# Chunk-end work of a Mamba and mixture-of-experts kernel moved between the scans of the next chunk

**Trace summary.** The page is one execution under the profiler, slowest core; times in us unless marked ns, Lnnn a source line. Parts: engine busy times, 40 slices in busy tenths (PEclk is TensorE's granted clock), DMA queues, the critical chain, the costliest instruction groups (busy, mean ns, idle before and its releaser), DMA issues.

```text
span 7531.3 us, 62174 instructions
## 1 busy us (share of the span) xinstructions
PE 4919.1 (65%) x12674; PEld 1608.8 (21%) x12674; DVE 5610.7 (74%) x6068; ACT 4143.5 (55%) x7116; POOL 3285.8 (44%) x1636
## 2 busy tenths in 40 slices
PE   3566667666666666676666666666666667666668
PEld 0112222222222222222222222222222222222223
DVE  5777777777777777777777777777777777777783
ACT  4555555555555555565555655555555555555554
POOL 3444444444444444444444444444444444444441
PEclk6688888888888888888888888878888888888889
DMA  5766666666666665666666666666666666666662
GB/s 160 180 160 161 154 170 157 168 156 159 161 162 170 153 160 148 168 169 159 153 155 166 171 162 155 159 168 158 172 160 159 158 166 168 162 156 161 164 170 56
DMA packets 202075, 1200.06 MB, mean 159 GB/s; under 512 B 36273, under 2 KB 37329, under 8 KB 70377
## 3 DMA queue, kind: packets, MB, share of 16 engines
q1 hardware_dynamic: 201704, 1196.90, 62.5%
HBM read 1112.87 MB, written 83.89 MB: 159 GB/s over the span
## 4 chain that ended last, share of the span: by engine, by line
DVE 27%; PE 21%; DMA 18%; issue 16%; ACT 10%; POOL 6%; DVEq 2%; SPq 1%; ACTq 0%; POOLq 0%
DMA dd<-spill 16%; PE ga L393 14%; DVE pa L835 12%; DVE hy L804 4%; POOL dd L986 3%; PE gd L413 2%; PE py L385 2%; POOL za L1006 2%; ACT ge L640 1%; DVE xn_s L904 1%; DVE za L864 1%; ACT ge L643 1%; DVE hc L841 1%; POOL v L1009 1%; SPq L336 1%
## 5 line engine op out<-in xcount | busy, mean ns | idle before, releaser
L986 POOL TENSOR_TENSOR dd<-dd,bs 128x1024 f32<-128x1024 f32 x1024 | 2464.3, 2407 | 3271.5 <-DMA dd<-spill 3270.2
L835 DVE TENSOR_TENSOR_SCAN pa<-pa,state,dd 128x512 f32<-128x512 f32 x2048 | 2584.2, 1277 | 190.1 <-ACT pa L609 166.3
L609 ACT ACTIVATE pa<-dd,small_s 128x512 f32<-128x512 f32 x2048 | 1385.1, 684 | 331.4 <-DMA dd<-spill 286.3
L604 ACT ACTIVATE state<-pa 128x2 f32 (+1 forms) x1024 | 175.2, 171 | 2053.5 <-DVE hy L804 1987.5
L804 DVE TENSOR_TENSOR hy<-pa,cs 128x1024 f32<-128x1024 f32 x1024 | 1247.7, 1218 | 33.2
L413 PE MATMUL gd<-hc,w_s 128*128 128x512 f32 x2048 | 1136.1, 681 | 184.8 <-DVE hc L841 184.5
L393 PE MATMUL ga<-tn_s,w_s 128*128 128x512 f32 x2048 | 1012.4, 630 | 72.4 <-ACT hc L593 48.9
L385 PE MATMUL py<-hy,red_s 128*32 128x512 f32 x4096 | 643.3, 705 | 155.6 <-DVE hy L804 155.6
L413 PEld LDWEIGHTS gd<-hc,w_s 128*128 128x128 f32 x2048 | 428.0, 219 | 856.0 <-issue 608.5
L393 PE MATMUL ga<-sq,mean_s 128*128 128x512 f32 x384 | 270.8, 827 | 462.7 <-ACT sq L637 307.5
L922 DVE SCALAR_TENSOR_TENSOR yg_s<-xcs,small_s,py 128x512 f32<-128x512 f32 x128 | 95.7, 748 | 613.4 <-PE py L385 612.7
(11 more groups left out here) (136 smaller groups left out, 6495.2 us busy)
## 6 DMA issues: line engine op xcount, KB each, us to landing
dd<-spill SPq DMA_DIRECT2D x1024, 768.0 KB, 6.1
dd<-spill SPq DMA_DIRECT2D x1024, 256.0 KB, 7.0
spill<-v SPq DMA_DIRECT2D x128, 512.0 KB
xn_s<-in_x SPq DMA_DIRECT2D x32, 512.0 KB, 11.7
x_s<-in_x SPq DMA_DIRECT2D x32, 512.0 KB, 10.9
out_y<-fin_s SPq DMA_DIRECT2D x64, 256.0 KB, 4.1
w_s<-in_w SPq DMA_DIRECT2D x2, 2048.0 KB
wf_s<-in_wf SPq DMA_DIRECT2D x1, 256.0 KB
```

Of the source, the lines that this page charges most:

```text
L604: f(to, pa[:, 2 * j % 4:2 * j % 4 + 2, T - 1], ACT.Copy).then_inc(sem["saved"], 1)
L609: f(pa[:, u % 4, :], dd[:, u // 2 % SLOTS, u % 2, 0, :], ACT.Exp, scale=col("A", group(u)[2])).then_inc(sem["exp"], 1)
L835: nc.vector.tensor_tensor_scan(pa[:, u % 4, :], pa[:, u % 4, :], dd[:, u // 2 % SLOTS, u % 2, 1, :], state_at(i % PER_IMAGE, n), ALU.mult, ...
L986: tt(at, at, bs[:, c % 2, :].unsqueeze(1).to_broadcast([P, 2, T]), ALU.mult).then_inc(sem["bx"], 1)
```

**Starting point.**

| what | before |
|---|---|
| time, median of 2 runs | 7533.84 us (7528.69 to 7539.0) |
| the profiled execution, its span | 7532.91 us, 7531.3 us |
| VectorE busy | 5610.7 us (74%) |
| TensorE matmul busy | 4919.1 us (65%) |
| ScalarE busy | 4143.5 us (55%) |
| GpSimd busy | 3285.8 us (44%) |
| DMA queue of the kernel | 62.5% of 16 engines, 159 GB/s |
| granted TensorE clock, mean | 0.826 |
| scans: line 835, 2048 of them | 2584.2 us, 1277 ns each |
| weighting: line 812, 256 | 164.2 us, 683 ns each |
| softplus on VectorE: lines 860, 864, 868, 873, 128 each | 558, 999, 946, 672 ns each |

**Reference program.**

```python
def mamba(x, ...):                       # x: one chunk, (Bt, L, 64)
    xc, z = split(x @ W_in.T)            # 128 channels each
    xc = silu(conv4(xc) + b_conv)
    x_dbl = xc @ W_xproj.T
    dt = softplus(x_dbl[..., :RK] @ W_dt.T + b_dt)
    Bm, Cm = x_dbl[..., RK:RK + 16], x_dbl[..., RK + 16:]
    a = exp(dt[..., None] * -exp(A_log))
    bx = dt[..., None] * Bm[:, :, None, :] * xc[..., None]
    h = scan(h = a_t * h + b_t)          # along the 4096 tokens
    y = sum_n(h * Cm) + xc * D_par
    return (y * silu(z)) @ W_outp.T

# conv branch: layernorm, mamba per chunk, layernorm, fc1, gelu, fc2, + skip * xs, W_out, batchnorm, silu
x = x + conv_branch(layernorm_c(x))
t = layernorm_t(tokens(x))               # "tail"
logits = t @ router_w.T
rw, re = top_k(softmax(logits), 2); combine = rw / rw.sum(), scattered to 8 experts
out = t + sum_e combine[:, e] * (gelu(t @ w1[e] + b1[e]) @ w2[e] + b2[e])
x = x + out
```

**Patch.** VectorE's D*x+y of a chunk moves from the chunk's end to unit 1 of the next chunk, and GpSimd's gate product follows it there. Tail scaling moves to unit 0 of chunk 2, the router to units 1 and 2, and top-k is cut into steps before and after the pair products of units 3 to 12. The weighting of the experts 0 to 3, with the matmuls that broadcast their weights, moves to units 3 to 6 of chunk 3. xc moves from unit 0 to the end of unit 1, and what hangs on it (DT, softplus, dt) comes one unit later. The rounding difference of the softplus moves from GpSimd to VectorE, and the maximum is taken in the instruction that adds the logarithm. The three convolution steps stand in unit 10, the exponential ahead of the cap in unit 11 instead of 12; the cap stays in unit 13. TensorE's order at the chunk ends and the order of the two PSUM banks follow.

```diff
-CONV_SLOTS = [10, 10, 11]
+CONV_SLOTS = [10, 10, 10]
+WEIGH_SLOTS = [3, 4, 5, 6]
...
@@ TensorE
+                        if c == 3 and on(1, i) and u + 1 in WEIGH_SLOTS:
+                            e = WEIGH_SLOTS.index(u + 1)
+                            to_dve(2, ("bc", e), [(sele_s[:, e, :], combT[:])])
-                        if late and u == {0: 0, 2: 11}.get(c):
+                        if late and u == {0: 4, 2: 11}.get(c):
...
-                        if on(prep(c), i) and u == 1:
+                        if on(prep(c), i) and u == 2:
                             pe.wait_ge(*after("xc", i, c))
                             to_act(c, "DT", [(wdt_s[:], xcs[:, par, :])])
...
                     if c == 2 and on(1, i):
                         for e in range(2):
                             up(c, e, 0)
                             up(c, e, 1)
-
-                            to_dve(c, ("bc", e), [(sele_s[:, e, :], combT[:])])
                             if e == 0 and on(0, i):
                                 reduce(c, 3)
...
@@ ScalarE
-                        if on(prep_in(c), i) and u == 12:
+                        if on(prep_in(c), i) and u == 11:
                             act.wait_ge(*after("conv", i, (c, KC - 2)))
...
@@ VectorE
-                            if u == 0:
-                                dve.wait_ge(*after("gate", i, (c - 1) % CH, back=1 if c == 0 else 0))
-                                dve.wait_ge(*after("yd", i, (c - 1) % CH, back=1 if c == 0 else 0))
-                                tt(xcs[:, par, :], acc, ge[:, 1, :], ALU.mult).then_inc(sem["xc"], 1)
-                            if u == 3:
-                                dve.wait_ge(*after("ga_evac", i, (c, "DT")))
-                                ts(v, v, 0.0, None, ALU.max).then_inc(sem["sp_max"], 1)
-                            if u == 4:
+                            if u == 5:
                                 dve.wait_ge(*after("sp_exp", i, c))
                                 ts(dr, ev, 1.0, 1.0, ALU.add, ALU.subtract).then_inc(sem["sp_round"], 1)
-                            if u == 5:
+                            if u == 6:
                                 dve.wait_ge(*after("sp_ln", i, c))
+                                stt(lnu, v, 0.0, lnu, ALU.max, ALU.add).then_inc(sem["sp_sum"], 1)
+                            if u == 7:
+                                dve.wait_ge(*after("sp_sum", i, c))
                                 dve.wait_ge(*after("sp_err", i, c))
-                                tt(lnu, lnu, dr, ALU.add).then_inc(sem["sp_sum"], 1)
-                            if u == 6:
-                                dve.wait_ge(*after("sp_sum", i, c))
-                                dve.wait_ge(*after("sp_max", i, c))
...
-                                tt(v2[:, 0, :], lnu, v, ALU.add).then_inc(sem["dt"], 1)
-                        if c == 3 and on(1, i) and u == 0:
-                            weigh(3)
+                                tt(v2[:, 0, :], lnu, dr, ALU.add).then_inc(sem["dt"], 1)
+                        if u == 1 and on(0 if c else 1, i):
+                            dve.wait_ge(*after("reduced", i, ((c - 1) % CH, 3), back=0 if c else 1))
+                            stt(yg[:, (c - 1) % 2, :], xcs[:, (c - 1) % 2, :], col("D"), py[:], ALU.mult, ALU.add).then_inc(sem["yd"], 1)
+                        if c == 3 and on(1, i) and u in WEIGH_SLOTS:
+                            weigh(WEIGH_SLOTS.index(u))
+                        if c == 2 and on(1, i) and u == 0:
+                            dve.wait_ge(*after("rstd_t", i, 0))
+                            for m in range(KT):
+                                ins = tt(tn[:, m, :], tn[:, m, :], rs2[:], ALU.mult)
+                            ins.then_inc(sem["tn"], 1)
+                        if c == 2 and on(1, i):
+                            topk(i, u, 0)
...
                         if u % 2 and on(0, i):
                             weight(c, u // 2)
-
-                    if c == 1 and on(1, i):
-                        dve.wait_ge(*after("rstd_t", i, 0))
...
-                    if on(0, i):
-                        dve.wait_ge(*after("reduced", i, (c, 3)))
-                        stt(yg[:, c % 2, :], xcs[:, c % 2, :], col("D"), py[:], ALU.mult, ALU.add).then_inc(sem["yd"], 1)
-                    if c == 1 and on(1, i):
-                        topk(i)
-                    if c == 2 and on(1, i):
-                        for e in range(3):
-                            weigh(e)
+                        if c == 2 and on(1, i):
+                            topk(i, u, 1)
+                        if on(prep(c), i):
+                            if u == 1:
...
+                                tt(xcs[:, par, :], acc, ge[:, 1, :], ALU.mult).then_inc(sem["xc"], 1)
+                            if u == 5:
+                                dve.wait_ge(*after("sp_round", i, c))
+                                tt(dr, ev, dr, ALU.subtract).then_inc(sem["sp_err"], 1)
...
@@ GpSimd
-                            if u == 4:
-
-                                pool.wait_ge(*after("sp_round", i, c))
-                                tt(dr, ev, dr, ALU.subtract).then_inc(sem["sp_err"], 1)
```

**Outcome.** Run time went down by 2.5%.

The kernel after takes 7341.84 us (7337.76 to 7345.91, 2 runs) against 7533.84 us: a ratio of 0.9753, 95% interval 0.9729 to 0.9777. It is 192 us faster, where 564 us were forecast.

The account below looks back on a forecast made before the run. The prediction took VectorE to set the pace, with the rest of its time waiting. It summed 460 + 190 + 100 = 750 us of gain, took off a quarter to about 560 us, and forecast 6970 us, range 6720 to 7250 us.

Parts of the forecast that it names:

- What bounds the kernel: Inside the chunks: VectorE sets the pace, busy 174.63 of 220.00 us; the rest is waiting, most at the four chunk ends.
- The softplus difference: Inside the chunks: moved from GpSimd to VectorE, paid for by merged maximum and sum; its 190.0 us wait should go.
- its way to a slower kernel: New steps lengthen every chunk while ScalarE's blocks, later spill and loads hold the third scan: near 7700 us; slower: 0.05.
- The cap: Inside the chunks: its input comes one unit earlier, so half of its 204.7 us wait is counted, 100 us.
- The wait of D*x+y for the last reduction: At the chunk ends: three of four parts of 612.7 us come back, some 460 us; ScalarE computes only two exponentials ahead.
- The weighting: End of chunk 2: nothing of its 314.3 us wait is counted; behind ScalarE's block the wait only changes its name.
- a quarter taken off: Off the 750 us sum: for new waits on exponentials and for top-k and weighting work that used idle time; leaves about 560.

**Why the prediction was wrong: the waits were counted, not what held the scans behind them.**

The forecast was 6970 us (6720 to 7250); the kernel took 7341.84 us. The direction was right and the size was three times too large. The main cause: the moved steps were put where they still cost their length, and the scans were held by things that the change left alone, so VectorE's idle time fell only from 1920.6 to 1711.7 us. It is shown by putting three pieces elsewhere with the same work, two that the change had moved and one that it had exposed: the softplus chain one unit earlier, the expert weighting behind dt, the fc2 addition behind the pair product. That kernel took 6974.48 us, a ratio of 0.9296 against 0.9753, and so has some 344 of the 372 us that were missing. That it comes so near the 6970 us is no support for the forecast's terms: the forecast was for the change without these moves.

In what follows, a chunk is 16 scans, one in each of the units 0 to 15; the third, in unit 2, is the first whose exponential ScalarE computes only behind its block of work at the end of the chunk before. dt is VectorE's last softplus step; behind it come the spill to DRAM and, in the queue behind the spill, the load for the chunk's last two scans, units 14 and 15. Times a round are means over 20 rounds of the trace.

- **What bounds the kernel (VectorE's list and its waits): right.** Its busy time is nearly the same, 5610.7 and 5624.5 us, and the gain is idle time. The stretch of 220.00 us that was read as one round was no whole one; a round takes 231.5 us before and 225.3 us after.
- **The softplus difference: its 190.0 us of wait for GpSimd should go, and merged instructions should pay for its move to VectorE. They went as a row, not as time.** VectorE's idle time between the third scan and dt fell from 6.1 to 4.3 us a round only, some 58 us in all, and the four softplus instructions took 466.3 us where the four before took 406.4: the merging did not pay. The chain was also moved a unit later, and in chunk 3 behind 5.1 us of weighting. From the third scan of a chunk to the end of dt it is now 15.9 to 20.3 us instead of 13.0 to 15.4, in sum 14.5 us a round longer; the prediction had named this as its way to a slower kernel. In chunks 0, 2 and 3 the scan of unit 14 follows dt at 18 to 19 us as before, although one unit less lies between them; VectorE is idle 3.6, 1.7 and 3.4 us of that, waiting for the load behind the spill. With the weighting behind dt, that stretch of chunk 3 grew by 1.3 us only, the one ahead of dt shrank by 7.0, and the kernel took 7164.22 us (0.9519): ahead of dt the work is paid in full, behind it it lies in a wait, until that wait is full (0.1 us was left). The mean granted TensorE clock was 0.800 in this kernel and in the kernel after, so this gain is not the clock's.
- **The cap (the limit put on the gate's exponential in unit 13): half of its 204.7 us of wait was counted. Nothing came.** Its wait fell to 2.2 us, but VectorE's idle time from dt to the scan of unit 14 rose from 7.8 to 9.2 us a round. That scan, behind the cap, now waits for GpSimd's product of the last pair, in most of the 193.8 us that scans wait for GpSimd. Before, ScalarE's exponential of that pair stood ahead of the cap's input in ScalarE's list, so that the cap waited for the same load. With that load ahead of the spill the 193.8 us fell to 21.6 us, the idle time of that stretch to 0.9 us a round, and the kernel took 7133.09 us (0.9500).
- **The wait of D*x+y for the last reduction: three of four parts of 612.7 us, some 460 us, were counted. This term was mis-sized: some 219 us came, because other waits held the first scans of the next chunk.** ScalarE's block was seen for chunk 2 alone. VectorE's idle time from the last scan to the next third scan, before and after (mean us a round): chunk 0 7.4 and 8.4, chunk 1 6.6 and 2.8, chunk 2 14.3 and 16.0, chunk 3 13.0 and 7.2. That is 6.8 us a round, or some 219 us in 32 rounds, with all other waits of the chunk ends in it. Behind chunk 0 it even grew: with D*x+y out of the way, the next step in VectorE's order that waits, the fc2 addition, waits 8 us there for TensorE, ahead of the pair product and xc (244.1 us in all). With it two units later the end of chunk 0 was 4.0 us shorter, the round 3.4 us, and the kernel took 7237.18 us (0.9614). Behind chunk 3, what is left is a wait of the round's first scan, 7.2 us after and 6.1 before; in the kernel after the profile names no releaser for it, and its cause stays open.
- **The weighting: nothing of its 314.3 us of wait was counted. Right.** The end of chunk 2 fell from 25.5 to 23.6 us, and VectorE's idle time there rose from 14.3 to 16.0: the wait stands at the third scan now. The weighting itself came back ahead of dt. TensorE's block there holds the third scan: with 8 of its matmuls left out the stretch lost 3.5 us and the kernel took 7220.15 us (0.9595).
- **Top-k: it was only part of a quarter taken off.** Chunk 1, from whose end it went, is the only chunk that got shorter, from 65.8 to 54.2 us: its end fell from 21.3 to 10.2 us, 3.8 us of that idle time, and it is the only one without a GELU block of ScalarE behind it.

**What to carry to other kernels.**

A wait that is taken away pays only up to the next thing that holds the same engine: for each wait, look for what else must be there before the step after it, and read the distance between two fixed points of the schedule (here dt and the scan of unit 14) in place of the row of the wait. Put work that fills gaps behind the step that feeds a long chain of transfers, not ahead of it. In an engine that runs its list in order, a step that may wait for another engine belongs behind the steps that are ready.

**What the runs showed of the hardware that was not expected.**

The order of two DMA issues was worth 2.5% with the same bytes: with the spill (512 KB) ahead of a 1 MB load, GpSimd's use of that load began 14.4 to 16.2 us behind dt, with the load ahead 6.3 to 6.6 us, though the load was issued only 2.6 us earlier. It goes as two transfers, and the delay is in the second: the first landed in either order 5.5 to 6.1 us after its issue, the second, of 256 KB, 11.7 to 13.4 us after its issue behind the spill and 6.3 to 6.5 us ahead of it (means over 20 rounds, by chunk). What holds it is not shown. With the load ahead, the next chunk's first load was issued 10.7 to 11.3 us behind dt (11.9 to 12.0 with the spill ahead).

The convolution step of VectorE took 754 ns in the mean of the kernel after and 1334 ns in the kernel with the load ahead of the spill. In the latter, half of the 384 steps ran beside a product of GpSimd and took 1920 ns in the mean, the other half took 747 ns. The pair product from PSUM (1.22 us) and the scan (1.28 us) kept their length. The Trainium skill, page "GPSIMD Engine Reference", section "Key points", says that GpSimd shares its SBUF interfaces with VectorE, with contention for VectorE instructions that have two SBUF inputs. The traces agree: the convolution step reads two tiles in SBUF, and the pair product and the scan each read one operand from PSUM. So a step of GpSimd that comes earlier is not free for VectorE: here the three convolution steps gave back 1.7 us a chunk in the mean of what the earlier load had won. The change itself met this too: the softplus's rounding difference, now on VectorE and with two inputs in SBUF, took 1514 ns in the 67 cases beside a product of GpSimd and 678 ns in the other 61.
